# Turning eight score tiles with VectorE's 32x32 blocks and SyncE transfers, and placing the side work anew

## The chip, the cores and the metric

The kernel runs on the 8 cores of one Trainium2 chip. Each core takes two of sixteen graphs and has all of the weights; the cores exchange nothing. The metric is the device time in microseconds (us) of the slowest core, the median over several runs.

## The reference, cut to what matters

The computation is one attention layer over a graph with a residual and a layer norm. `adj` (512x512 per graph, 0 or 1) says which nodes a node may attend to.

```python
q, k, v = heads(x @ Wq), heads(x @ Wk), heads(x @ Wv)      # 8 heads of 32
scores = einsum('bhnd,bhmd->bhnm', q, k) / sqrt(32)
scores = where(adj, scores, -inf)
attn = softmax(scores, axis=-1)                            # (16, 8, 512, 512)
out = relu(einsum('bhnm,bhmd->bhnd', attn, v)) @ Wo
return layernorm(x + out)                                  # x: (16, 512, 256) float32
```

## The kernel before, in words

All orders are written out by hand: each engine runs its own list of instructions, and semaphores tie the lists together. Nothing is reordered by a scheduler.

For each of a core's two graphs (b = 0, 1) there are 32 steps. A step is one head of one tile of 128 nodes: 128 rows of scores against 512 nodes. `place(b, s)` gives the group g (four heads), the tile t and the head h of step s: the head changes fastest, then the tile, then the group, so that a group has 16 steps. Over both graphs a step has the number n = 32b + s. The groups are called first (n 0 to 15), second, third (n 32 to 47) and fourth (n 48 to 63). The text below counts steps of the second graph as s.

One step passes through three engines:

1. TensorE multiplies Q and K of the step into one of three PSUM banks (`scores`, L333, one matmul of 96x512 from `stacks`, issued three steps ahead).
2. VectorE scales the scores, adds the mask and takes the row minimum (`mask_and_min`, L808), into one of eight slots of `probs`.
3. ScalarE takes the exponential and the row sum (L675).
4. TensorE turns the 128x512 tile in four 128x128 transposes (`turn`, L347) into one of two PSUM banks `tr_ps`.
5. The turned tile is copied to `probs_t`: even steps by ScalarE (L685), odd ones by VectorE (L824). VectorE does the copy of step s at the place of mask s+3, ScalarE at the place of exponential s+2.

When all of a group's tiles lie in `probs_t`, `attend` (L408) multiplies them with V in 16 matmuls; for the fourth group this is `attend_part` (L428), in three parts of 2, 1 and 1 tiles. Before it stands `spread_rden` or `spread_part`, which brings the reciprocal row sums into the layout of the result. The result passes through a ReLU on VectorE (L857, or L864 for a part).

Between the steps TensorE has side work at places given by tables of `if s == ...`: the projections to Q and K of the second graph (L353), to V (L385), `attend`, and the output projection of the first graph (L454) and of the second (L478, L484). TensorE runs its list in order; a side job that waits holds all steps behind it.

SyncE issues all loads and stores but one. The 96-row `stacks` are made by 12 SBUF-to-SBUF transfers per group (L262), each of 32 partitions. Its list ends with the second load of x for the residual (L293, after both halves of z are added), and the stores.

Of the kernel before, what the change touches and what calls it, by code (L numbers as in the profile page):

```python
# [21 lines left out]
F32 = mybir.dt.float32  # L22
# [6 lines left out]
P = 128  # L29
# [4 lines left out]
def build(nc, x, x_t, adj, wq, wk, wv, wo, out):  # L34
# [16 lines left out]
    PARTS = ((0, 2), (2, 3), (3, 4))  # L51
    assert (B, NT, DT, HG, NG) == (2, 4, 2, 4, 2)
# [5 lines left out]


    COPIES_A = [n for n in range(B * STEPS) if n % 2 == 0 or n == B * STEPS - 1]  # L60
    COPIES_V = [n for n in range(B * STEPS) if n not in COPIES_A]

# [4 lines left out]
    with ExitStack() as ctx:  # L67
# [19 lines left out]
        xt_hi = sb("xt_hi", [P, B, DT, N], F32R)  # L87
        xt_lo = sb("xt_lo", [P, B, DT, N], F32R)

        qk_parts = sb("qk_parts", [P, NG, 4, N], F32R)  # L90
# [12 lines left out]
        relu_hi, relu_lo = xt_hi[:, 0], xt_lo[:, 0]  # L103
# [13 lines left out]
        out_sb = w_in[:, 0:2].rearrange("p w c d -> p (w c) d")  # L117

# [28 lines left out]
        s_copied_v = sem("s_copied_v")  # L147
        s_av = sem("s_av")
# [44 lines left out]
        STACKED = 3 * 16  # L193

# [22 lines left out]
        q_tile = tr_ps[:, 0, :P]  # L217

# [21 lines left out]
        def _(sp):  # L240
# [11 lines left out]
            def stack(b, g):  # L252
# [7 lines left out]
                for h in range(HG):  # L260
                    for r, parts in enumerate(pairs):
                        sp.dma_start(stacks[r * DK:(r + 1) * DK, :, HG * g + h, :].bitcast(F32),  # L262
                                     qk_parts[h * DK:(h + 1) * DK, g, parts, :].bitcast(F32)
                                     ).then_inc(s_stack[g][h], 16)

# [24 lines left out]
            stack(1, 1)  # L290

# [12 lines left out]
        def _(pe):  # L304
            def side_by_side(t):
# [6 lines left out]
                for n, (qp, kp) in enumerate(((HIGH[0], HIGH[1]), (LOW[0], HIGH[1]), (HIGH[0], LOW[1]))):  # L312
# [7 lines left out]
                    for h in range(HG):  # L320
                        rows = slice(h * DK, (h + 1) * DK)
                        last = pe.matmul(bank(HG * t + h), qk_parts[rows, 0, qp, cols(t)],  # L322
                                         qk_parts[rows, 0, kp, :], start=(n == 0), stop=(n == 2))
# [12 lines left out]
            def turn(b, s):  # L336
                n = STEPS * b + s
                if n == 1:

                    pe.wait_ge(s_masked, HG)  # L340
                if n >= 2 and n % 2 == 0:
                    pe.wait_ge(s_copied_a, upto(COPIES_A, n - 2))
                elif n >= 2:
                    pe.wait_ge(s_copied_v, upto(COPIES_V, n - 2))
                pe.wait_ge(s_exped, n + 1)
                for m in range(NT):
                    last = pe.transpose(tr_ps[:, n % 2, cols(m)], probs[:, n % SLOTS, cols(m)], ident[:])  # L347
                last.then_inc(s_turned, 1)

            def project_qk(b, which, g, dst, cs=range(DT)):  # L350
                for c in cs:
                    for n, (wp, xp) in enumerate(((w_hi, xt_hi), (w_hi, xt_lo), (w_lo, xt_hi))):
                        last = pe.matmul(dst, wp[:, which, c, cols(g)], xp[:, b, c, :],  # L353
# [786 lines left out]
```

## Time and profile before

| what | value |
|---|---|
| median of 3 runs | 104.92 us (104.63 to 105.05) |
| profiled execution | 104.93 us |
| its span (core 6, the slowest) | 103.1 us; all cores 102.1 to 103.1 us |
| TensorE (PE) busy | 94.1 us, 91% of the span |
| VectorE (DVE) busy | 80.3 us, 78% |
| ScalarE (ACT) busy | 77.0 us, 75% |
| GpSimd (POOL) busy | 39.9 us, 39% |
| chain that ended last | PE 73%, DVE 13%, DMA 6% |
| of it `turn` (L347) | 24% |

The span runs from the first to the last instruction; the profiled execution's own time is 1.8 us longer. The busy shares are averages over stages: the start (to about 20 us) is held by loads and the first projections, the middle by the steps, and the end (from about 93 us) by the last output tiles. In the timeline a ScalarE or VectorE instruction is listed with its whole length, while the next may begin up to 0.1 us before it ends, so times from start to start are shorter than the listed means.

### The profile page before, as it was taken

How to read it: one execution, taken by the hardware profiler on the slowest of the kernel's cores; microseconds unless marked ns; L12 is line 12 of the kernel's file. 1: busy time of each engine (PE TensorE's matmuls, PEld its weight loads, DVE VectorE, ACT ScalarE, POOL GpSimd, SP SyncE). 2: the span in 40 equal slices, each digit the busy share in tenths (PEclk: the TensorE clock that was granted, in tenths of full speed). 3: DMA queues.
4: the chain of work that ended last, by engine and by line, in shares of the span. 5: the costliest groups of instructions: out<-in, count | busy, mean ns of one | idle time of the engine just before them, and what ended most of it. 6: DMA issues, size and time to landing. Idle time of an engine off the chain costs nothing.

```text
span 103.1 us, 2249 instructions; the slowest of 8 cores (102.1 to 103.1 us)
## 1 busy us (share of the span) xinstructions
PE 94.1 (91%) x735; PEld 68.5 (66%) x735; DVE 80.3 (78%) x216; ACT 77.0 (75%) x189; POOL 39.9 (39%) x48
## 2 busy tenths in 40 slices
PE   5999989699999999999999999998999999999800
PEld 2366548478999878845599993737993847789500
DVE  1234899999996998948899994969768797788860
ACT  4212389989999999959989999868947597479210
POOL 3000869700000399994399900007200007049900
PEclk9999999999999999999999999999999999999996
DMA  1659968488966980488857880000000071001353
GB/s 44 184 139 274 341 193 203 110 203 203 207 157 140 148 295 25 99 203 203 155 184 176 204 204 2 0 10 0 3 0 0 0 160 50 3 0 35 123 191 68
DMA packets 9372, 12.74 MB, mean 123 GB/s; under 512 B 1168, under 2 KB 4752, under 8 KB 9360
## 3 DMA queue, kind: packets, MB, share of 16 engines
q1 hardware_dynamic: 9216, 12.46, 48.0%
q10 hardware_dynamic: 144, 0.13, 0.5%
q8 instruction: 6, 0.10, 0.4%
q14 instruction: 6, 0.05, 0.3%
HBM read 5.24 MB, written 1.05 MB: 61 GB/s over the span
## 4 chain that ended last, share of the span: by engine, by line
PE 73%; DVE 13%; DMA 6%; issue 2%; SPq 1%; ACT 1%; DVEq 0%
PE tr_ps L347 24%; PE sc_ps L333 12%; PE av_ps L408 11%; DVE probs L808 6%; DMA xt_in<-in_x_t 6%; PE work_ps L353 6%; PE work_ps L385 6%; PE work_ps L454 3%; PE av_ps L428 3%; DVE probs_t L824 2%; DVE mask L814 2%; PE work_ps L363 1%; PE work_ps L395 1%; PE work_ps L444 1%; PE sc_ps L322 1%
## 5 line engine op out<-in xcount | busy, mean ns | idle before, releaser
L675 ACT ACTIVATE probs<-probs,row_min 128x512 f32<-128x512 f32 x64 | 46.2, 724 | 6.4 <-DVE row_min L808 6.2
L808 DVE CUSTOM_DVE_ANT_0 probs<-sc_ps,mask 128x512 f32<-128x512 f32 x62 | 41.9, 683 | 8.2 <-PE sc_ps L333 7.3
L347 PE MATMUL tr_ps<-ident,probs 128*128 128x128 f32 x256 | 38.4, 274 | 1.5 <-DVE probs_t L824 1.3
L347 PEld LDWEIGHTS tr_ps<-ident,probs 128*128 128x128 f32 x256 | 30.8, 140 | 8.1 <-DVE probs_t L824 2.3
L333 PE MATMUL sc_ps<-stacks 96*128 96x512 f32 x56 | 25.6, 457 | 0.0
L685 ACT COPY probs_t<-tr_ps 128x512 f32<-128x512 f32 x33 | 18.9, 574 | 4.4 <-PE tr_ps L347 4.3
L824 DVE COPY probs_t<-tr_ps 128x512 f32<-128x512 f32 x31 | 21.2, 685 | 0.0
L333 PEld LDWEIGHTS sc_ps<-stacks 96*128 96x128 f32 x56 | 10.6, 189 | 6.6 <-issue 5.4
L675 ACT ACTIVATION_READ_ACCUMULATOR probs<-probs,row_min 128x1 f32 x64 | 12.3, 193 | 0.0
L408 PE MATMUL av_ps<-probs_t,v_sb 128*32 128x512 f32 x96 | 11.7, 599 | 0.0
L1017 POOL CAST w_hi<-w_in 128x256 fp32r<-128x256 f32 (+1 forms) x4 | 2.2, 555 | 24.1 <-DMA w_in<-in_L_gnn_Wo 15.1
L1067 POOL CAST xt_hi<-relu_t 128x512 fp32r<-128x512 f32 x3 | 1.8, 616 | 22.6 <-DVE relu_t L857 22.6
L1027 POOL TENSOR_SCALAR mask<-adj_in 128x512 bf16<-128x512 int32 x4 | 7.7, 1936 | 0.3
L493 PE MATMUL sc_ps<-mask 128*128 128x512 bf16 x15 | 5.8, 569 | 1.2 <-DVE mask L922 1.2
L1048 POOL TENSOR_TENSOR qk_parts<-w_in,qk_parts 128x512 fp32r<-128x512 f32 x4 | 5.2, 1290 | 0.3
L808 DVE DVE_READ_ACCUMULATOR2_ANT row_min<- 128x1 f32 x64 | 5.3, 82 | 0.0
L408 PEld LDWEIGHTS av_ps<-probs_t,v_sb 128*32 128x32 f32 x96 | 2.4, 109 | 4.2 <-issue 4.2
L385 PE MATMUL work_ps<-w_hi,xt_hi 128*128 128x256 f32 x16 | 5.1, 318 | 0.0
L1109 POOL TENSOR_SCALAR w_in<-v_sb,mean_var,rstd 128x256 f32<-128x256 f32 x4 | 5.0, 1260 | 0.2 <-POOL rstd L1106 0.2
L493 PEld LDWEIGHTS sc_ps<-mask 128*128 128x128 bf16 x15 | 2.0, 138 | 4.5 <-issue 3.0
L829 DVE TENSOR_TENSOR xt_lo<-xt_in,xt_hi 128x512 fp32r<-128x512 f32 x2 | 1.4, 692 | 4.1 <-ACT xt_hi L690 4.1
L385 PE MATMUL work_ps<-w_lo,xt_hi 128*128 128x256 f32 x16 | 4.5, 282 | 0.0
(139 smaller groups left out, 142.8 us busy)
## 6 DMA issues: line engine op xcount, KB each, us to landing
stacks<-qk_parts SPq DMA_DIRECT2D x48, 128.0 KB, 2.3
xt_in<-in_x_t SPq DMA_DIRECT2D x4, 256.0 KB, 4.5
adj_in<-in_adj SPq DMA_DIRECT2D x4, 256.0 KB, 7.8
adj_in<-in_adj SPq DMA_DIRECT2D x1, 1024.0 KB, 7.8
xt_in<-in_x SPq DMA_DIRECT2D x2, 512.0 KB, 5.0
out<-w_in SPq DMA_DIRECT2D x4, 128.0 KB, 1.8
out<-adj_in SPq DMA_DIRECT2D x3, 128.0 KB, 2.7
w_in<-in_L_gnn_Wq SPq DMA_DIRECT2D x2, 128.0 KB, 5.1
```

Source lines behind the costliest of these rows:

```text
L333: pe.matmul(bank(n), stacks[:, 0, HG * g + h, cols(t)], stacks[:, 1, HG * g + h, :], start=True, stop=True).then_inc(s_scored, 1)
L347: last = pe.transpose(tr_ps[:, n % 2, cols(m)], probs[:, n % SLOTS, cols(m)], ident[:])
L353: last = pe.matmul(dst, wp[:, which, c, cols(g)], xp[:, b, c, :], start=(c == 0 and n == 0), stop=(c == DT - 1 and n == 2))
L385: last = pe.matmul(work_ps[:, bank, i * D:(i + 1) * D], xp[:, b, c, cols(t)], wp[:, 2, c, :], start=(n == 0), stop=(n == 3 * DT - 1))
L408: last = pe.matmul(av_ps[h * DK:(h + 1) * DK, :], v_sb[:, b, m, c0:c0 + DK], probs_t[g][:, h, m, :], start=(m == 0), stop=(m == NT - 1))
L493: pe.matmul(sc_ps[:, 0, :], warm[:, :P], warm, start=True, stop=True)
L675: act.activation(probs[:, s % SLOTS, :], probs[:, s % SLOTS, :], ACT.Exp, bias=row_min[:, s:s + 1], scale=-1.0, accum_out=den[:, g, HG * t ...
L685: act.copy(probs_t[g][:, h, :, cols(t)], tr_ps[:, n % 2, :].rearrange("p (m n) -> p m n", m=NT)).then_inc(s_copied_a, 1)
L808: dve.tensor_tensor_reduce(probs[:, s % SLOTS, :], bank(n), mask[:, t, :], NEG_SCALE, 3.0e38, ALU.add, ALU.min, row_min[:, s:s + 1]).then_ ...
L824: dve.tensor_copy(probs_t[g][:, h, :, cols(t)], tr_ps[:, n % 2, :].rearrange("p (m n) -> p m n", m=NT)).then_inc(s_copied_v, 1)
L1027: start_met(pool.tensor_scalar(mask[:, t, :], adj_in[:, t, :], 0.0, NEG_EDGE, ALU.is_equal, ALU.mult)).then_inc(s_mask, 1)
L1048: pool.tensor_tensor(qk_parts[:, g, LOW[which], :], qk_copy[which], qk_parts[:, g, HIGH[which], :].bitcast(F32), ALU.subtract).then_inc(s_ ...
```

## The change

Eight of the 64 steps are no longer turned by TensorE: the odd heads of tiles 0, 1 and 2 of the third group (s = 1, 3, 5, 7, 9, 11 of the second graph) and of tile 0 of the fourth (s = 17, 19). For these, VectorE transposes the 128x512 tile in 32x32 blocks straight from `probs` (`turn_blocks`, in the place of its copy), and SyncE moves the blocks to their partitions: once all blocks of a group are done, 16 transfers of 32 partitions each (`move_blocks`), those of the third group in runs of 192 numbers, four to a partition, those of the fourth in runs of 64. The copies of other odd heads of these groups go to the same buffers in the same layout. `attend(2)` and `attend_part(0)` wait for the moved blocks (`s_moved`). The two PSUM banks of `turn` alternate over the steps that are still turned.

Room for the blocks is found in `qk_parts` and in parts of `xt_hi`/`xt_lo` that are free by then, which are split by group and by graph for it; the first block of a group waits until the stacks of that group have been made.

The side work stands at other steps on TensorE, ScalarE and VectorE. In the second graph: V's projection at s = 1, 2, 3, 7 (before 0, 2, 4, 5), `attend(1)` whole at 11 (half at 9, half at 13), its ReLU after mask 14 (16), the output projection at 16, 17, 18, 21 (17, 18, 18, 19), `attend(2)` half at 23 and quarters at 25 and 26 (halves at 21 and 24), its ReLU at 29 (27), `attend_part(0)` at 28 (26), the ReLU of that part after mask 31 (29).

Core of the diff (places abridged, renamings of `qk_parts` and `xt_*` left out):

```diff
+    BY_BLOCKS = {2: 3, 3: 1}
+    BLOCKED = [n for n in range(B * STEPS) if n % 2 and n % GS // HG < BY_BLOCKS.get(n // GS, 0)]
+    TURNED = [n for n in range(B * STEPS) if n not in BLOCKED]
+        MOVED = HG * HG * 16
+            def move_blocks(n):
+                sp.wait_ge(s_blocked, upto(BLOCKED, GS * (n + 1) - 1))
+                run = 2 * DK * BY_BLOCKS[n]
+                for shift in range(HG):
+                    for a in range(HG):
+                        c = (a + shift) % HG
+                        to = moved[n].rearrange("p (m a r) -> p m a r", m=NT, a=HG)
+                        of = blocks[n].rearrange("p (m c r) -> p m c r", m=NT, c=HG)
+                        sp.dma_start(to[c * DK:(c + 1) * DK, :, a, :run],
+                                     of[a * DK:(a + 1) * DK, :, c]).then_inc(s_moved[n], 16)
             stack(1, 1)
+            sp.wait_ge(s_av, 1)
+            move_blocks(2)
+            move_blocks(3)
             sp.wait_ge(s_z, 2)
             sp.dma_start(x_res, x_d[1]).then_inc(s_xres, 16)
...
             def turn(b, s):
                 n = STEPS * b + s
+                if n in BLOCKED:
+                    return
...
             def attend(n, ms):
+                    if n == 2:
+                        pe.wait_ge(s_moved[n], MOVED)
...
             def attend_part(p, ms=range(NT)):
                     if p == 0:
                         pe.wait_ge(s_relu, LAST)
+                        pe.wait_ge(s_moved[LAST], MOVED)
...
-                        if s == 21:
+                        if s == 23:
                             attend(2, (0,))
...
-                        if s == 26:
+                        if s == 28:
                             pe.wait_ge(s_z, 2)
                             spread_part(0)
                             attend_part(0)
...
+            def turn_blocks(n):
+                g, t, h = place(n // STEPS, n % STEPS)
+                first = n % GS == 1
+                if first:
+                    for i in range(HG):
+                        dve.wait_ge(s_stack[n // GS - NG][i], 2 * STACKED)
+                dve.wait_ge(s_exped, n + 1)
+                to = blocks[n // GS].rearrange("p (k t h q) -> p h t k q", k=NT * HG, h=2, q=DK)
+                dve.transpose(to[:, h // 2, t], probs[:, n % SLOTS, :].rearrange("p (k q) -> p k q", q=DK)
+                              ).then_inc(s_blocked, 1)
             def copy_turned(b, s):
+                if n in BLOCKED:
+                    turn_blocks(n)
+                    return
```

TensorE's list around `attend(1)` in the second graph before, s = 7 to 10 (`ident,w_in` is the spreading of the second group's reciprocals, `av_ps` the attend, x8 half of it):

```order
L333 MATMUL sc_ps<-stacks 128x512
L347 MATMUL tr_ps<-ident,probs 128x128 x4
L395 MATMUL work_ps<-ident,w_in 128x128 x4
L333 MATMUL sc_ps<-stacks 128x512
L347 MATMUL tr_ps<-ident,probs 128x128 x4
L333 MATMUL sc_ps<-stacks 128x512
L347 MATMUL tr_ps<-ident,probs 128x128 x4
L408 MATMUL av_ps<-probs_t,v_sb 32x512 x8
L333 MATMUL sc_ps<-stacks 128x512
```

The same place in the changed kernel, s = 8 to 12:

```order
L393 MATMUL sc_ps<-stacks 128x512
L410 MATMUL tr_ps<-ident,probs 128x128 x4
L393 MATMUL sc_ps<-stacks 128x512
L458 MATMUL work_ps<-ident,w_in 128x128 x4
L393 MATMUL sc_ps<-stacks 128x512
L410 MATMUL tr_ps<-ident,probs 128x128 x4
L393 MATMUL sc_ps<-stacks 128x512
L473 MATMUL av_ps<-probs_t,v_sb 32x512 x16
L393 MATMUL sc_ps<-stacks 128x512
```

The turns of s = 9 and 11 are gone, and the whole attend stands at s = 11, behind the score of step 14; before, its first half stood at s = 9, behind the score of step 12.

VectorE's list in the same stretch in the changed kernel, masks 13 and 14 (each an ISA pair; the last transposed block is that of s = 11):

```order
L876 ISA probs,row_min<-sc_ps,mask 128x512
L876 ISA row_min 128x1
L876 ISA probs,row_min<-sc_ps,mask 128x512
L876 ISA row_min 128x1
L895 STREAM_TRANSPOSE blocks<-probs 128x16x32
L941 SCALAR_TENSOR_TENSOR relu_t<-av_ps,relu_t 128x512
L876 ISA probs,row_min<-sc_ps,mask 128x512
L876 ISA row_min 128x1
L876 ISA probs,row_min<-sc_ps,mask 128x512
L876 ISA row_min 128x1
L908 COPY probs_t<-tr_ps 128x16x32
```

The same places in the list before:

```order
L808 ISA probs,row_min<-sc_ps,mask 128x512
L808 ISA row_min 128x1
L808 ISA probs,row_min<-sc_ps,mask 128x512
L808 ISA row_min 128x1
L824 COPY probs_t<-tr_ps 128x4x128
L808 ISA probs,row_min<-sc_ps,mask 128x512
L808 ISA row_min 128x1
L808 ISA probs,row_min<-sc_ps,mask 128x512
L808 ISA row_min 128x1
L824 COPY probs_t<-tr_ps 128x4x128
L857 SCALAR_TENSOR_TENSOR relu_t<-av_ps,relu_t 128x512
```

The copies from PSUM are transposes from SBUF now, and the ReLU of `attend(1)` stands ahead of mask 15 where it stood behind mask 16.

The end of SyncE's list in the changed kernel, from the second graph's first stacks (`blocks` are those of the third group, `moved<-qk_parts` those of the fourth):

```order
L306 DMA stacks<-qk_parts 32x2x512 x12
L345 DMA xt_in<-in_x 128x4x256
L306 DMA stacks<-qk_parts 32x2x512 x12
L319 DMA probs_t<-blocks 32x4x192 x16
L319 DMA moved<-qk_parts 32x4x64 x16
L353 DMA xt_in<-in_x 128x4x256
L356 DMA out<-w_in 128x256 x4
L359 DMA out<-adj_in 128x256 x3
L71 UNCONDITIONAL_BRANCH
```

Thirty-two transfers now stand between the last stacks and the second load of x for the residual; before, nothing did.

## Rows read from the trace of the kernel before

**Rows 1.** By stretch: us, busy of PE, PEld, DVE, ACT, POOL; PEclk; DMA share, GB/s.
```profile
19.00:20.00 1.00, 0.20 (x1) 0.00 (x0) 1.00 (x4) 0.93 (x2) 0.98 (x1) 1.00 0.23 47
54.00:60.00 6.00, 6.00 (x49) 5.56 (x48) 5.63 (x16) 5.99 (x16) 4.99 (x5) 1.00 0.84 191
...
66.00:72.00 6.00, 5.58 (x41) 3.14 (x40) 5.11 (x13) 4.78 (x15) 1.90 (x2) 1.00 0.01 4
...
101.00:103.00 2.00, 0.00 (x0) 0.00 (x0) 0.00 (x0) 0.00 (x0) 0.00 (x0) 0.64 0.22 38
```
**Rows 2.** Chain of waits, by time: start, length, what.
```profile
52.01 0.23 PE sc_ps L333
52.25 0.44 PE tr_ps L347 x4
...
62.05 1.85 PE av_ps L408 x16
...
75.96 0.72 PE work_ps L454 x6
...
82.09 0.44 PE work_ps L395 x4
...
84.38 0.43 PE sc_ps L333
...
85.93 0.57 PE work_ps L444 x16
86.50 1.73 PE av_ps L428 x32
...
90.11 0.43 PE sc_ps L484 x2
```
**Rows 3.** Groups by line and shape, 50 to 96 us.
```profile
L808 DVE CUSTOM_DVE_ANT_0 probs<-sc_ps,mask 128x512 f32<-128x512 f32 x31 | 20.8, 680 | 4.1 <-PE sc_ps L333 3.8
```
**Rows 4.** Timeline of ScalarE: start, length, operation.
```profile
54.55 0.71 ACT L675 ACTIVATE probs<-probs,row_min 128x512 f32<-128x512 f32 x1
...
65.29 0.72 ACT L675 ACTIVATE probs<-probs,row_min 128x512 f32<-128x512 f32 x1
...
66.71 0.57 ACT L685 COPY probs_t<-tr_ps 128x512 f32<-128x512 f32 x1
67.18 0.72 ACT L675 ACTIVATE probs<-probs,row_min 128x512 f32<-128x512 f32 x1
```
**Rows 5.** Timeline of VectorE.
```profile
55.03 0.68 DVE L808 CUSTOM_DVE_ANT_0 probs<-sc_ps,mask 128x512 f32<-128x512 f32 x1
...
56.46 0.69 DVE L824 COPY probs_t<-tr_ps 128x512 f32<-128x512 f32 x1
57.06 0.68 DVE L808 CUSTOM_DVE_ANT_0 probs<-sc_ps,mask 128x512 f32<-128x512 f32 x1
...
61.18 0.68 DVE L808 CUSTOM_DVE_ANT_0 probs<-sc_ps,mask 128x512 f32<-128x512 f32 x1
...
61.79 0.69 DVE L808 CUSTOM_DVE_ANT_0 probs<-sc_ps,mask 128x512 f32<-128x512 f32 x1
```
**Rows 6.** Transfers into the stacked Q and K: issue time, and time to landing.
```profile
L262 SPq DMA_DIRECT2D stacks<-qk_parts x48: 592/597/1884, 13.4 to 60.0; - x48
...
DMA to landing us min/median/max: 2.3/2.3/4.0
```
**Rows 7.** SyncE's queue over the span.
```profile
49.05 0.59 SPq L289 DMA_DIRECT2D xt_in<-in_x  x1
52.60 8.02 SPq L262 DMA_DIRECT2D stacks<-qk_parts  x12
81.78 0.37 SPq L293 DMA_DIRECT2D xt_in<-in_x  x1
```
**Rows 8.** Landing of the last load of x, issued at 81.78 us.
```profile
DMA to landing us min/median/max: 5.4/5.4/5.4
```
**Rows 9.** Additions of the residual on VectorE, L893.
```profile
L893 DVE TENSOR_TENSOR adj_in<-sc_ps,xt_in x2: 392/393/394, 92.6 to 95.1; 128x256 f32<-128x256 f32 x2
```

More of the change, by code:

```diff
@@ L57, in build @@
     out_d = out.rearrange("b (t p) d -> b p t d", p=P)
-    COPIES_A = [n for n in range(B * STEPS) if n % 2 == 0 or n == B * STEPS - 1]
-    COPIES_V = [n for n in range(B * STEPS) if n not in COPIES_A]
+    BLOCKED = [n for n in range(B * STEPS) if n % 2 and n % GS // HG < BY_BLOCKS.get(n // GS, 0)]
+    TURNED = [n for n in range(B * STEPS) if n not in BLOCKED]
+    COPIES_A = [n for n in TURNED if n % 2 == 0 or n == B * STEPS - 1]
+    COPIES_V = [n for n in TURNED if n not in COPIES_A]
     def upto(steps, n):
@@ L86, in build @@
         warm = mask[:, NT - 1]
-        xt_hi = sb("xt_hi", [P, B, DT, N], F32R)
-        xt_lo = sb("xt_lo", [P, B, DT, N], F32R)
-        qk_parts = sb("qk_parts", [P, NG, 4, N], F32R)
+        with nc.sbuf_tensor("xt_parts1", [P, 2, DT, N], F32R) as second_parts:
+            pass
+        x_rows = sb("moved3", [P, 4 * N])
+        xt_parts = [sb("xt_parts0", [P, 2, DT, N], F32R), second_parts]
+        xt_hi, xt_lo = [part[:, 0] for part in xt_parts], [part[:, 1] for part in xt_parts]
+        with nc.sbuf_tensor("qk_parts0", [P, 4, N], F32R) as first_parts:
+            pass
+        blocks2 = sb("blocks2", [P, BY_BLOCKS[2], 2 * N])
+        qk_parts = [first_parts, sb("qk_parts1", [P, 4, N], F32R)]
         HIGH, LOW = (1, 2), (0, 3)
@@ L117, in build, with moved_part @@
         out_sb = w_in[:, 0:2].rearrange("p w c d -> p (w c) d")
+        odd_rows = probs_t[0][:, 2:4].rearrange("p h m n -> p (h m n)")
+        ROW = 2 * NT * P
+        blocks = {2: blocks2[:].rearrange("p r n -> p (r n)"),
+                  3: qk_parts[1][:].rearrange("p r n -> p (r n)").bitcast(F32)[:, :ROW * BY_BLOCKS[3]]}
+        MOVED_TILES = {2: NT, 3: 2 if BY_BLOCKS[3] else 0}
+        moved = {2: odd_rows, 3: x_rows[:]}
+        def moved_part(n, h):
+            return moved[n].rearrange("p (m a t h q) -> p h m t a q", m=NT, a=HG, h=2, q=DK)[:, h // 2]
         z = v_sb[:, 0]
@@ L147, in build @@
         s_copied_v = sem("s_copied_v")
+        s_blocked = sem("s_blocked")
+        s_moved = {n: sem(f"s_moved{n}") for n in BY_BLOCKS}
         s_av = sem("s_av")
@@ L321, in side_by_side @@
                         rows = slice(h * DK, (h + 1) * DK)
-                        last = pe.matmul(bank(HG * t + h), qk_parts[rows, 0, qp, cols(t)],
-                                         qk_parts[rows, 0, kp, :], start=(n == 0), stop=(n == 2))
+                        last = pe.matmul(bank(HG * t + h), qk_parts[0][rows, qp, cols(t)],
+                                         qk_parts[0][rows, kp, :], start=(n == 0), stop=(n == 2))
                         if n == 2:
@@ L352, in project_qk @@
                     for n, (wp, xp) in enumerate(((w_hi, xt_hi), (w_hi, xt_lo), (w_lo, xt_hi))):
-                        last = pe.matmul(dst, wp[:, which, c, cols(g)], xp[:, b, c, :],
+                        last = pe.matmul(dst, wp[:, which, c, cols(g)], xp[b][:, c, :],
                                          start=(c == 0 and n == 0), stop=(c == DT - 1 and n == 2))
@@ L384, in project_v @@
                     for xp, wp in ((xt_hi, w_hi), (xt_lo, w_hi), (xt_hi, w_lo)):
-                        last = pe.matmul(work_ps[:, bank, i * D:(i + 1) * D], xp[:, b, c, cols(t)],
+                        last = pe.matmul(work_ps[:, bank, i * D:(i + 1) * D], xp[b][:, c, cols(t)],
                                          wp[:, 2, c, :], start=(n == 0), stop=(n == 3 * DT - 1))
```

198 lines of the change are left out of this document (106 added, 92 removed).

## The prediction

> **What bounds the kernel now.** I read the table by stretch first. TensorE is busy in all of 54 to 60 us and in 5.58 of 6 us of 66 to 72, at a granted clock of 1.00 [rows 1]: it paces the second graph. But ScalarE stands at 5.99 of 6 us in 54 to 60 and VectorE at 5.63; both fall off only later (4.78 and 5.11 in 66 to 72). So a lighter TensorE can gain nothing at once in the first ten steps, where ScalarE is just as full; it gains by being early at the side work, which holds up the other two from about 62 us on. The chain of waits says the same: matmul after matmul, 0.23 us for a score, 0.44 for a turn, 1.85 for half an attend [rows 2]. VectorE's masks waited 3.8 us for scores after 50 us [rows 3]. Then I read SyncE's queue, because the change puts 32 transfers there: it is empty from 60.6 us (52.60 + 8.02) to 81.78 [rows 7].
>
> **TensorE's saving.** Eight turns of 0.44 us go: 3.5 us. The side work keeps its instructions. Each group of attend matmuls makes the next score 0.43 instead of 0.23 us [rows 2]; there is one such group fewer at `attend(1)` and one more at `attend(2)`: nothing. 3.5 us is the ceiling as long as TensorE never waits.
>
> **VectorE and ScalarE.** Eight copies from PSUM become eight transposes from SBUF of the same 512 columns. No row shows one. The nearest is the copy it replaces, 0.60 us from start to start (56.46 to 57.06) [rows 5]; no wider row bounds it, so from below I allow 0.4 us (it reads SBUF, not PSUM, and a gain there would only move the blocks 1 us earlier), from above twice the copy, 1.2 us. I take 0.60, so VectorE's load is unchanged. It gains a little freedom: a block waits for the exponential alone, not for a turn as well.
>
> **When the third group's blocks are done.** VectorE starts mask 5 at 55.03 us [rows 5]; I leave that, since ScalarE held the steps there. Up to the end of mask 14 it has ten masks of 0.61 and four transposes or copies of 0.60: 55.03 + 6.1 + 2.4 = 63.5. The block of s = 11 follows: 64.1. ScalarE allows it: two exponentials and a copy take 1.89 us (65.29 to 67.18), a copy 0.46 [rows 4], so exponential 11 starts near 54.55 + 3.5 x 1.89 + 2 x 0.46 = 62.1. SyncE starts to issue at 64.2.
>
> **How fast SyncE issues.** This is the number on which all hangs. The nearest rows are the transfers into the stacks, also between 32 partitions of SBUF and 32 others: median 0.597 us of issue, twelve in 8.03 us, the last landing 2.3 us after its issue [rows 6, 7]. That is 0.64 us a piece and about 0.38 us extra once in a batch. The other bound is 0.37 us for a load of x into 128 partitions with nothing ahead of it [rows 7]; in the slow direction single issues go up to 1.88 us [rows 6]. A load of x right behind the other batch, at 49.05, took 0.59 [rows 7]. The moved pieces are smaller (98 KB and 33 KB for a transfer, against 131 KB), but the issue is what takes the time, and 32 partitions are what the slow ones have in common. I take 0.64 plus the extra. Sixteen then take 10.6 us: 64.2 to 74.8, the last issued at 74.2 and landed at 76.5.
>
> The Trainium skill ("DMA: Bandwidth & Descriptors", Anatomy of one DMA) gives a transfer, on the queue of GpSimd, about 2.0 us fixed and bytes / 436 GB/s. For 131 KB that is 2.3 us, which is what the row has; for 98 and 33 KB it would be 2.2 and 2.1, an estimate that would bring the two landings 0.1 and 0.2 us earlier.
>
> **When TensorE is at `attend(2)`.** Score 14 stands ahead of the whole `attend(1)` now, and needs mask 11, which ends at 55.03 + 7 x 0.61 + 3 x 0.60 = 61.1. With the score, `attend(1)` starts near 61.4 and takes 2 x 1.85: 65.1. From there to the end of step 23 stand twelve scores (12 x 0.23 + 0.20), ten turns (4.4) and four output tiles of 0.72 [rows 2]: 10.2 us. I add 0.3 for short waits at masks 15 and 16, which now come after the ReLU of `attend(1)`. TensorE arrives at 75.6. It waits until 76.5: 0.9 us.
>
> **When it is at `attend_part(0)`.** From 76.5: half an attend 1.85; step 24 with its late score 0.87; step 25 with spreading and a quarter 0.67 + 0.44 + 0.93; step 26 0.87 + 0.93; step 27 0.87; step 28 0.67 + 0.57 for the spreading [rows 2]. That is 8.7 us, 85.2, with 0.1 for edges 85.3. The fourth group's blocks are done when block 19 is, after mask 22, near 73.5; SyncE is still at the first batch until 74.8, so the second runs behind it: 74.8 to 85.4, the last issued at 84.8, landed at 87.1. TensorE waits 1.8 us. Behind it in its list stand tile 0's output, the turns of 29 to 31 and all of the end.
>
> **The sum.** `attend_part(0)` began at 86.50 and tile 0 ended at 90.54 (90.11 + 0.43) [rows 2]: 4.04 us, of which 1.54 are the steps 27 and 28 (0.43 + 0.44 + 0.23 + 0.44), now in front. What stays is 2.5, and about 0.2 for the ReLU of the part, which no step covers any more. Tile 0 ends at 87.1 + 2.7 = 89.8 instead of 90.5; the rest is the same work. The profiled execution took 104.93 us, as good as the median of 104.92: 104.93 - 0.74 = 104.2 us. So of 3.5 us saved, some 2.7 are given back in two waits for transfers. The waits themselves do not cost clock: at 19 to 20 us TensorE was busy for 0.20 of 1 us and kept a granted clock of 1.00 [rows 1]; it is down (0.64) in 101 to 103 us, where TensorE is idle throughout. The second load of x for the residual is issued at 85.5 instead of 81.78 and lands 5.4 us later [rows 7, 8], at 90.9; VectorE first read it at 92.6 [rows 9], so it stays hidden by 1.7 us.
>
> **The rivals.**
>
> *The transfers are hidden.* If an issue is that of a load of x (0.37, some 0.43 from one to the next), the first batch lands near 73.3 and the second, which then waits for block 19, near 82.5, both before TensorE comes. Arrival at `attend_part(0)` is 85.3 - 0.9 = 84.4, tile 0 ends at 87.1: 3.4 us won, 101.5; with waits that I can't see 101.8 us. It decides below 0.55 us from issue to issue. For it: smaller pieces, an empty queue. Against it: no stack transfer took less than 0.592 us of issue, not even the first of the batch at 52.60, which found an empty queue [rows 6, 7]. 27%.
>
> *Slower issues.* The second landing is 64.2 + 31 issues + 3.1 us, so each 0.01 us of an issue moves the end by 0.31 us. A moved transfer has 128 pieces where one into the stacks has 64. If that makes it 0.75 us, the second landing is at 90.5, 3.4 us later: 107.6 us, slower than before. The two kernels are even at 0.664 us, only 0.02 above what I take; at 1.0 it would be 115. For it: the piece counts. Against it: x's load has 512 pieces and the shortest issue. 17%.
>
> *Transposes cost double.* At 1.2 us six of them, less what VectorE idles there, push block 11 by 3.4 us, and both landings with it: 107.6 us, again slower than before. It decides from 0.15 us more than a copy. For it: it is another operation, with its result in strips of 32. Against it: the copy, the mask and the ReLU over 512 columns all take the same. 9%. The Trainium skill ("VectorE: DVE Perf Modes", The three transpose paths) has 311 ns for 128x128 in bf16; four such would be 1.24 us as an estimate, and the sum by it is this rival's. "Vector Engine (DVE) Microarchitecture Reference" says one element per cycle and lane, by which it would be the copy's 0.60.
>
> *No change.* The gain goes in waits for masks and exponentials between 65 and 85 us, with VectorE at 5.1 of 6 us already: 104.9 us. 7%.
>
> **How the numbers follow.** The forecast has 40%; with 0.02 us of error in the pace its own range is 103.2 to 105.4, and about 20 of the 40 lie more than 0.5% (0.5 us, what a measurement of this kernel can tell) below 104.9, 14 within, 6 above. Hidden transfers: 27, all faster. Slower issues: 17, of which 15 slower and 2 within. Double transposes: 9, slower. No change: 7, within. Faster 0.47, same 0.23, slower 0.30. For 8 in 10 the range leaves out the far end of the slow cases and the best of the hidden one: 101.6 to 107.7.
>
> **What would show it.** TensorE should reach `attend(2)` near 75.6 us and `attend_part(0)` near 85.3, each with a wait ended by a transfer (0.9 and 1.8 us); SyncE's queue should show 32 issues of 0.60 us from 64.2 to 85.4; a transpose should take 0.6 to 0.7 us. Where the issues are below 0.5 us, or the waits are missing, the first rival holds; where block 11 ends after 65 us, VectorE was mis-sized. If turns wait for ScalarE in 66 to 75 us, my arrivals are too early and the transfers matter less.

## The result and the profile after

The changed kernel takes 106.87 us (106.36 to 111.59, 4 runs), the kernel before 104.82 us beside it. The ratio is 1.018 (95% interval 1.011 to 1.024): slower, by 1.9 us, where 104.2 us was forecast. Single executions run several per cent long; ratios and differences, here and below, leave them out, and for the changed kernel the mean of the other three is 106.70 us.

The profiled execution is the one of 111.59 us, so it is read core by core. Span and mean granted clock of some cores:

```profile
core 0: 102.9 us, clock 1.000
...
core 2: 109.8 us, clock 0.963
core 3: 105.3 us, clock 0.978
core 4: 105.3 us, clock 0.987
...
core 7: 103.4 us, clock 0.997
```

Core 0 has a mean clock of 1.000 and the shortest span of the eight, 102.9 us; in the other three executions the slowest cores have spans of 104.6 to 105.5 us. The other cores here, on both dies, lie above core 0 by up to 7 us. First core 0 alone. Table by stretch (busy time of PE, PEld, DVE, ACT, POOL; clock; DMA share; GB/s):

```profile
48.00:54.00 6.00, 6.00 (x47) 3.63 (x40) 3.98 (x11) 4.24 (x12) 5.72 (x4) 1.00 0.93 241
54.00:60.00 6.00, 5.15 (x39) 4.55 (x38) 6.00 (x18) 5.97 (x16) 2.46 (x3) 1.00 0.90 210
```

Against [rows 1], TensorE's load has fallen in 54 to 60 us from 6.00 to 5.15 of 6, as wanted, and ScalarE (5.97) and VectorE (6.00) are full: they set the pace now. In 48 to 54 us ScalarE and VectorE are busy for only 4.24 and 3.98 us. The same stretch of the kernel before:

```profile
48.00:54.00 6.00, 6.00 (x48) 4.09 (x41) 5.26 (x15) 5.73 (x16) 3.25 (x3) 1.00 0.72 173
```

There they were at 5.73 and 5.26. With the first graph's places as before (third group in blocks, an experiment below) they are back at 5.73 and 5.17:

```profile
48.00:54.00 6.00, 6.00 (x44) 3.83 (x38) 5.17 (x14) 5.73 (x15) 2.94 (x3) 1.00 0.58 163
```

So the idle time comes with the first graph's new places. In core 0 half of its `attend` stands at 47.3 us, and VectorE waits 2.05 us for the score behind it.

TensorE's timeline in core 0 (start, length, operation, idle time before it and what ended it); x32 is a whole attend, x16 half of one:

```profile
62.39 0.63 PE L410 MATMUL tr_ps<-ident,probs 128*128 128x128 f32 x4 [0.35 <-ACT probs L741]
...
63.19 3.64 PE L473 MATMUL av_ps<-probs_t,v_sb 128*32 128x512 f32 x32
69.80 0.66 PE L410 MATMUL tr_ps<-ident,probs 128*128 128x128 f32 x4 [0.52 <-DVE probs_t L908]
...
78.45 1.92 PE L473 MATMUL av_ps<-probs_t,v_sb 128*32 128x512 f32 x16
...
88.29 0.38 PE L494 MATMUL av_ps<-probs_t,v_sb 128*32 128x256 f32 x1 [0.96 <-DMA moved<-qk_parts]
```

The forecast had `attend(1)` start at 61.4; it starts at 63.2, right behind the turn of step 10, which waited for its exponential. `attend(2)` starts at 78.45 without a wait for transfers, 2.9 us later than the arrival forecast for it (75.6). From one to the other pass 15.3 us where 14.2 were forecast: turns now wait for VectorE's copies (0.52 us at 69.80, 0.22 at 77.87). `attend_part(0)` starts at 88.3, after 0.96 us of waiting for the second batch.

VectorE in the same core (mask 5, the transpose of step 11, the ReLU of `attend(1)`):

```profile
55.69 0.65 DVE L876 CUSTOM_DVE_ANT_0 probs<-sc_ps,mask 128x512 f32<-128x512 f32 x1
...
64.19 0.71 DVE L895 STREAM_TRANSPOSE blocks<-probs 128x512 f32<-128x512 f32 x1
66.96 0.69 DVE L941 SCALAR_TENSOR_TENSOR relu_t<-av_ps,relu_t 128x512 f32<-128x512 f32 x1 [2.07 <-PE av_ps L473]
```

Mask 5 starts at 55.69, not at 55.03 as in [rows 5]; the last block of the third group is done at 64.9, not 64.1; and VectorE then has nothing for 2.07 us, until the whole `attend(1)` is over. All six transposes of this group:

```profile
L895 DVE STREAM_TRANSPOSE blocks<-probs x6: 708/708/709, 55.1 to 64.2; 128x512 f32<-128x512 f32 x6
```

A transpose takes 708 ns as listed and 0.63 us from start to start (55.06 to 55.69), against 0.60 for the copy it replaces [rows 5]. The Trainium skill ("Vector Engine (DVE) Microarchitecture Reference", The reshape front-end and per-opcode configuration) says that the 32x32 transpose keeps up one element per cycle and lane; the trace agrees in that it costs what the copy costs. The estimate of 1.24 us in the prediction, worked out from the 311 ns of the Trainium skill ("VectorE: DVE Perf Modes", The three transpose paths), is not borne out.

SyncE's queue in core 0, and then in core 2, the slowest:

```profile
64.97 11.58 SPq L319 DMA_DIRECT2D probs_t<-blocks  x16
76.59 10.27 SPq L319 DMA_DIRECT2D moved<-qk_parts  x16
86.90 0.59 SPq L353 DMA_DIRECT2D xt_in<-in_x  x1
```

```profile
65.14 12.45 SPq L319 DMA_DIRECT2D probs_t<-blocks  x16
77.63 11.79 SPq L319 DMA_DIRECT2D moved<-qk_parts  x16
```

Most issues are 0.60 us, 0.64 from start to start, as forecast from [rows 6, 7]. But a few take 0.8 to 2.1 us: one of 1.55 in core 0, and four in core 2, among them the 1.69 at 73.3 and the last, of 2.11, at 87.3. The first batch takes 11.6 to 12.5 us over the eight cores, the second 10.0 to 11.9, where I had 10.6 for both. The landing follows the issue as forecast. KB (of 1024 bytes, so that 96.0 are the 98 KB of the text) and median us to landing are

```profile
probs_t<-blocks SPq DMA_DIRECT2D x16, 96.0 KB, 2.2
...
moved<-qk_parts SPq DMA_DIRECT2D x16, 32.0 KB, 1.9
```

so 2.2 and 1.9 us. The Trainium skill ("DMA: Bandwidth & Descriptors", Anatomy of one DMA) gives, for GpSimd's queue, a fixed 2.0 us and bytes over 436 GB/s; the estimate from it is 2.2 and 2.1, near both.

Core 2 reaches `attend_part(0)` at 88.2 us and waits until 92.8, 4.6 us. That wait, the same wait in core 4, and core 3's wait at `attend(2)`:

```profile
92.84 0.60 PE L494 MATMUL av_ps<-probs_t,v_sb 128*32 128x256 f32 x1 [4.62 <-DMA moved<-qk_parts]
```

```profile
90.48 0.38 PE L494 MATMUL av_ps<-probs_t,v_sb 128*32 128x256 f32 x1 [2.72 <-DMA moved<-qk_parts]
```

```profile
80.23 3.58 PE L473 MATMUL av_ps<-probs_t,v_sb 128*32 128x512 f32 x16 [1.65 <-DMA probs_t<-blocks]
```

Every core but core 0 waits for the first batch, six of them 0.4 to 0.6 us and core 3 1.65; for the second all wait but core 3, 0.9 to 4.6 us. Core 2 by stretch:

```profile
84.00:90.00 6.00, 4.22 (x43) 2.40 (x39) 5.07 (x18) 3.47 (x10) 2.74 (x4) 1.00 0.23 42
90.00:96.00 6.00, 3.16 (x32) 1.59 (x32) 0.00 (x0) 1.31 (x5) 5.24 (x5) 0.62 0.54 158
96.00:103.00 7.00, 7.00 (x77) 5.79 (x71) 3.46 (x11) 3.00 (x6) 0.00 (x0) 0.84 0.05 19
```

Behind the wait TensorE runs at half the clock (0.62 in the mean of 90 to 96). A part of 1.73 us [rows 2] takes 3.6 us there. Core 3's half of an attend takes 3.58 us in place of 1.92 behind a wait of 1.65 us, and core 4 keeps 1.00 behind one of 2.72. From the start of `attend_part(0)` to the end of the core pass 14.6 to 14.8 us in the four cores that run this stretch at full clock (0, 3, 4 and 7), and 16.0 to 17.0 in those whose clock fell (1, 2, 5 and 6).

### The profile page after: what moved, and what is told of

Its sections match the earlier page's. It is cut to its first block, busy times and chain, and to the rows that moved or that the text cites. A ratio compares the mean times of both kernels' runs of the same rounds, so it can differ in the third digit from the quotient of the medians.

```text
span 109.8 us, 2216 instructions; the slowest of 8 cores (102.9 to 109.8 us)
## 1 busy us (share of the span) xinstructions
PE 94.9 (86%) x703; PEld 66.4 (60%) x703; DVE 79.7 (73%) x216; ACT 76.7 (70%) x189; POOL 39.7 (36%) x48
## 4 chain that ended last, share of the span: by engine, by line
SPq 34%; PE 34%; DMA 9%; DVE 9%; issue 7%; POOL 4%; POOLq 0%; DVEq 0%
SPq L319 19%; SPq L306 15%; PE sc_ps L559 5%; DMA moved<-qk_parts 5%; PE tr_ps L410 5%; DMA w_in<-in_L_gnn_Wo 5%; PE av_ps L494 4%; PE av_ps L473 4%; DVE probs L876 3%; PE sc_ps L393 3%; PE work_ps L426 2%; DVE blocks L895 2%; PE work_ps L448 2%; POOL qk_parts L1132 1%; PE sc_ps L550 1%
## 5 line engine op out<-in xcount | busy, mean ns | idle before, releaser
L410 PE MATMUL tr_ps<-ident,probs 128*128 128x128 f32 x224 | 34.0, 275 | 3.0 <-DVE probs_t L908 1.3
L410 PEld LDWEIGHTS tr_ps<-ident,probs 128*128 128x128 f32 x224 | 26.8, 141 | 10.5 <-issue 2.7
L393 PE MATMUL sc_ps<-stacks 96*128 96x512 f32 x56 | 24.9, 450 | 0.1
L908 DVE COPY probs_t<-tr_ps 128x512 f32<-128x512 f32 x21 | 14.4, 685 | 1.8 <-PE tr_ps L410 1.8
L393 PEld LDWEIGHTS sc_ps<-stacks 96*128 96x128 f32 x56 | 10.4, 189 | 6.4 <-issue 3.6
L1151 POOL CAST xt_parts<-relu_t 128x512 fp32r<-128x512 f32 x3 | 1.8, 616 | 24.8 <-DVE relu_t L941 24.7
L494 PE MATMUL av_ps<-probs_t,v_sb 128*32 128x128 f32 (+1 forms) x48 | 4.7, 392 | 4.6 <-DMA moved<-qk_parts 4.6
L787 ACT COPY relu_t<-work_ps 128x128 f32<-128x128 f32 (+1 forms) x3 | 0.9, 302 | 11.0 <-PE work_ps L510 11.0
L448 PE MATMUL work_ps<-w_hi,xt_parts 128*128 128x256 f32 x32 | 6.5, 295 | 0.0
L494 PEld LDWEIGHTS av_ps<-probs_t,v_sb 128*32 128x32 f32 x48 | 2.4, 129 | 6.1 <-issue 6.1
L416 PE MATMUL work_ps<-xt_parts,w_hi 128*128 128x512 f32 x16 | 5.6, 428 | 0.0
L473 PEld LDWEIGHTS av_ps<-probs_t,v_sb 128*32 128x32 f32 x96 | 2.5, 108 | 4.9 <-issue 4.0
```

The source lines that it names most:

```text
L393: pe.matmul(bank(n), stacks[:, 0, HG * g + h, cols(t)], stacks[:, 1, HG * g + h, :], start=True, stop=True).then_inc(s_scored, 1)
L410: last = pe.transpose(tr_ps[:, k % 2, cols(m)], probs[:, n % SLOTS, cols(m)], ident[:])
L448: last = pe.matmul(work_ps[:, bank, i * D:(i + 1) * D], xp[b][:, c, cols(t)], wp[:, 2, c, :], start=(n == 0), stop=(n == 3 * DT - 1))
L473: last = pe.matmul(av_ps[h * DK:(h + 1) * DK, :], v_sb[:, b, m, c0:c0 + DK], turned(n, h, m, 0, NT), start=(m == 0), stop=(m == NT - 1))
L494: last = pe.matmul(av_part(p)[h * DK:(h + 1) * DK], v_sb[:, 1, m, c0:c0 + DK], turned(LAST, h, m, *PARTS[p]), start=(m == 0), stop=(m == N ...
L908: dve.tensor_copy(turned_to(n), tr_ps[:, TURNED.index(n) % 2, :].rearrange("p (m a q) -> p m a q", m=NT, a=HG)).then_inc(s_copied_v, 1)
```

## The experiments

Times are medians, with the kernel before beside them at 104.8 us in each set. The starting theory (A): the places cost VectorE and ScalarE idle time, and the end is set by the core whose second batch lands last, whose clock may then fall. Rivals: the places are the whole loss (B), or they are good and the transfers eat the gain (C); the fall of the clock has nothing to do with the wait (E).

**Places alone, transfers left out, one group alone**

The new places with no step in blocks:

```diff
-    BY_BLOCKS = {2: 3, 3: 1}
+    BY_BLOCKS = {2: 0, 3: 0}
```

> The new places of the side work alone: no step is turned in blocks, no transfers, all 64 steps by TensorE. Theory A (the loss sits in the wait for transfers and in the clock that falls in it): this is near the kernel before, 104.5 to 106 us, somewhat slower than before since the whole of attend(1) at one step idles VectorE and ScalarE for 2 us, but it has no slow cores: all cores' spans within 1 us. Rival B (the places are what makes it slow): 106.5 us or more, with no transfer in it. Rival C (the places are good and the transfers eat the gain): 104 us or less.

Measured: 106.42 us, ratio 1.015 (1.011 to 1.019). The places alone cost 1.6 us: more than the 106 us at most that theory A allowed, and just under the 106.5 of rival B. The cores' spans lie 2.3 us apart, where theory A had 1. TensorE's attends:

```profile
65.75 3.64 PE L474 MATMUL av_ps<-probs_t,v_sb 128*32 128x512 f32 x32
...
81.44 1.92 PE L474 MATMUL av_ps<-probs_t,v_sb 128*32 128x512 f32 x16
```

The same with all blocks, but the transfers left out:

```diff
-            move_blocks(2)
-            move_blocks(3)
...
-                to = blocks[n // GS].rearrange("p (k t h q) -> p h t k q", k=NT * HG, h=2, q=DK)
+                to = moved[n // GS].rearrange("p (k t h q) -> p h t k q", k=NT * HG, h=2, q=DK)
```

> The changed kernel with the 32 transfers left out: VectorE writes its blocks straight to where they would be moved to, and they stay on their partitions, so the weights of eight steps are not at their places in the product. Same turns saved, same places. Theory A: TensorE reaches attend(2) near 78.3 us as in the changed kernel and attend_part(0) near 87, never waits there, no core's clock falls; 103.0 to 104.0 us, so that the whole gain without transfers is about 1 us and not 3.4. Rival (my own first sum): 101.5 us. Rival B: as slow as the changed kernel, 106 us.

Measured: 103.96 us, ratio 0.992 (0.989 to 0.995).

```profile
63.18 3.64 PE L470 MATMUL av_ps<-probs_t,v_sb 128*32 128x512 f32 x32
...
78.22 1.92 PE L470 MATMUL av_ps<-probs_t,v_sb 128*32 128x512 f32 x16
...
86.45 0.64 PE L507 MATMUL work_ps<-ident,rden 128*32 128x128 f32 x16
```

TensorE reaches `attend(2)` at 78.2 and goes into `attend_part(0)` at 86.9 without a wait: the arrival is late on its own account, no transfer has a part in it. Between the two kernels lie 2.5 us, at `attend(2)` 3.2: with the places held, eight turns of 0.44 us are worth 2.5 us of the time.

Only the third group in blocks, one batch of transfers, and all 16 steps of the fourth turned by TensorE:

```diff
-    BY_BLOCKS = {2: 3, 3: 1}
+    BY_BLOCKS = {2: 3, 3: 0}
```

> Only the third group's six steps in blocks: one batch of 16 transfers, the wait at attend_part(0) is gone and two turns are back (0.9 us of TensorE). Theory A: the second batch, which starts only when the first has been issued, is what the slowest core waits for; without it 103.8 to 105 us, no fall of the clock. Rival D (the wait for the first batch at attend(2) is the one that counts): 105.5 us or more.

Measured: 104.47 us, ratio 0.9965 (0.994 to 0.999). No core of its trace waits for a transfer. The changed kernel, with the fourth group's two blocks and their batch, is 2.2 us slower than this one although two turns (0.9 us) are gone. So the first batch hurts little, the second does. It follows that neither B nor C holds: the changed kernel is the kernel before + 1.6 (places) - 2.5 (turns) + 2.7 (transfers) = +1.9 us, before rounding.

**Keeping TensorE busy in the wait**

```diff
-                        pe.wait_ge(s_moved[LAST], MOVED)
+                        pe.wait_ge(s_moved[LAST], MOVED // 2)
+                        for i in range(8, 15):
+                            pe.wait_ge(s_each[i], 16)
+                            pe.matmul(av_ps[:], warm[:, :P], warm, start=True, stop=True)
+                        pe.wait_ge(s_each[15], 16)
```

> The changed kernel with one small matmul of 512 columns on TensorE (its result overwritten) after the landing of each of transfers 8 to 14 of the second batch, so that the wait before attend_part(0) is broken into pieces of about 0.7 us. Theory A: cores that waited 3 to 5 us keep the granted clock at 1.00 behind it; the slow runs of 110 us go, median 105.5 to 106.3 us. Rival E (the fallen clock is a separate state of the die and not made by the wait): the clock still falls to 0.5 in some cores and the times spread as before, 106.4 to 111 us.

Measured: 106.72 us (105.87 to 107.75), ratio 1.016 (1.008 to 1.024), against 1.018 for the changed kernel. No difference that can be told, and inconclusive on the clock: in the four runs no core's mean clock is under 0.987, but in three of the four runs of the changed kernel neither. Nothing shows that those lose clock, as the kernel before has means from 0.981 up; what is left for them to lose is the wait itself. This kernel's trace shows how large that is with a second batch of 10.0 to 10.9 us: `attend_part(0)` begins at 88.0 to 89.3 us over the cores, against 85.5 to 86.9 with the transfers left out.

**Where the places cost**

The first graph's places as before, everything else as in the kernel without blocks:

```diff
-                        if s == 27:
+                        if s == 25:
                             attend(0, (0,))
-                        if s == 28:
+                        if s == 25:
                             attend(0, (1,))
...
-                        if s == 11:
+                        if s == 13:
                             copy_qk(0, 1)
```

> No blocks (as e1_places), and the first graph's side work back at its places of before; the second graph's stays at the new ones. e1_places was 1.6 us over the kernel before. Theory A: at mask 5 of the second graph the changed kernel was 0.6 us later than before, so the first graph's places are worth about 0.6 us and the second's about 1.0: 105.6 to 106.0 us. Rival: all of it comes from the second graph (attend(1) whole at one step, attend(2) and attend_part(0) later): 106.3 us or more. Other rival: all from the first: 104.8 us.

Measured: 105.67 us, ratio 1.009 (1.005 to 1.012). The first graph's places cost 0.75 us, the second's 0.9, near theory A's 0.6 and 1.0.

The same, with the third group in blocks:

```diff
     BY_BLOCKS = {2: 3, 3: 0}
...
-                        if s == 27:
+                        if s == 25:
                             attend(0, (0,))
```

> Only the third group's blocks (as e3_third, 104.47 us), first graph's places as before. If the 0.6 us of the first graph's places carries through: 103.7 to 104.1 us. Rival: steps are held by ScalarE from 54 us on, or by the first batch's landing near 78 us, so an earlier start of the second graph is lost: 104.3 to 104.6 us.

Measured: 103.96 us, ratio 0.9915 (0.989 to 0.9945). Of the first graph's 0.75 us, 0.5 come through, and this kernel beats the one before.

That kernel with `attend(1)` in two halves again:

```diff
-                        if s == 11:
+                        if s == 9:
                             attend(1, (0,))
...
-                        if s == 11:
+                        if s == 13:
                             attend(1, (3,))
...
-                        if s == 14:
+                        if s == 16:
                             relu(1)
```

> e6_third_first with attend(1) in two halves at s = 9 and 13 again and its ReLU behind mask 16, as before, instead of whole at 11. Theory A: the whole attend idles VectorE for 2.1 us and ScalarE behind it, and TensorE waits for them later, so two halves give 0.3 to 1 us: 103.0 to 103.7 us. Rival: the extra late score (0.2 us) and a later attend cost as much as the idling: no change from e6_third_first.

Measured: 104.75 us, ratio 0.9995 (0.996 to 1.003): 0.8 us worse, where I expected 0.3 to 1 us better. The attends, and TensorE's wait at the output projection (engine, line, what it waited for, us, times, longest):

```profile
60.77 1.92 PE L474 MATMUL av_ps<-probs_t,v_sb 128*32 128x512 f32 x16
...
65.59 1.92 PE L474 MATMUL av_ps<-probs_t,v_sb 128*32 128x512 f32 x16
...
79.41 1.92 PE L474 MATMUL av_ps<-probs_t,v_sb 128*32 128x512 f32 x16 [0.52 <-DMA probs_t<-blocks]
```

```profile
PE work_ps L522 <- POOL xt_parts L1155: 1.0, 1, 1.0
```

The ReLU now comes late for the output projection, which stands at s = 16: TensorE waits 1.0 us for GpSimd's split of it, and then 0.5 us for the first batch. So the two halves weren't tried alone, but together with a ReLU that is too late for its reader; that VectorE idles for 2.1 us behind the whole attend is measured, what it would be worth to avoid it is not.

**The queue**

Half of the second batch issued by GpSimd, everything else as in the changed kernel:

```diff
-            move_blocks(3)
+            move_blocks(3, (0, 1))
...
             widen(2)
+            pool.wait_ge(s_blocked, len(BLOCKED))
+            for shift in (2, 3):
+                for a in range(HG):
...
+                    pool.dma_start(to[c * DK:(c + 1) * DK, :, a, :run],
+                                   of[a * DK:(a + 1) * DK, :, c]).then_inc(s_moved_p, 16)
```

> The changed kernel with eight of the second batch's sixteen transfers issued by GpSimd, which is idle from 73 to 84 us, and eight by SyncE. Theory A: SyncE's queue is what makes the second landing late, 16 issues of 0.60 us and more behind the first batch; now the second batch lands near 83 to 85 us, ahead of TensorE's arrival at 87, and the time is that of e2_stay plus the first batch's wait: 104.0 to 104.7 us. Rival F (the transfers themselves or GpSimd's issues are slow, 1 us each, or they hold back the split of the ReLU on GpSimd): 106 us or more.

Measured: 104.77 us, ratio 0.996 (0.992 to 1.000). Core 0, SyncE's queue and then GpSimd's:

```profile
65.04 11.76 SPq L320 DMA_DIRECT2D probs_t<-blocks  x16
76.84 5.15 SPq L320 DMA_DIRECT2D moved<-qk_parts  x8
```

```profile
76.39 4.59 POOL L1192 DMA_DIRECT2D moved<-qk_parts  x8 [3.47 <-DVE qk_parts L897]
```

Eight issues of GpSimd take 4.59 us, 0.57 each, no more than SyncE's, and both queues are through by 82 us. No core's TensorE waits for the second batch any more, and 2.3 us come back (ratio 1.018 to 0.996).

Both good edits together, all eight steps in blocks (the first graph's places as in the experiment above):

> All eight steps in blocks, the second batch shared between SyncE and GpSimd (as e8_shared, 104.77 us), first graph's places as before. If both gains add as they did for the third group (0.5 us): 103.9 to 104.4 us, as good as e6_third_first (103.96) but not better, since the first batch's late issues hold it. Rival G (two turns more saved, 0.9 us, now come through): 103.0 to 103.5 us, faster than e6_third_first.

Measured: 103.66 us (103.37 to 103.95), ratio 0.990 (0.987 to 0.9925). It is the fastest kernel of this study, 1.1 us under the kernel before, and 0.3 us under the one with the third group alone, whose interval (0.989 to 0.9945) overlaps with this one's. It came out under the forecast 103.9; the rival's 103.0 to 103.5 is missed as well. The waits from 60 us on in the slowest core that have to do with the attends:

```profile
DVE relu_t L943 <- PE av_ps L474: 2.1, 1, 2.1
...
DVE relu_t L950 <- PE av_ps L496: 1.6, 2, 1.0
```

No transfer is among them (of the other cores one waits 0.3 us for the first batch); the longest that is left is VectorE's 2.1 us behind the whole `attend(1)`.

Four steps in blocks in place of six, their batch begun earlier:

```diff
-    BY_BLOCKS = {2: 3, 3: 0}
+    BY_BLOCKS = {2: 2, 3: 0}
```

> e6_third_first with only tiles 0 and 1 of the third group in blocks: four steps instead of six, so 0.9 us more of turns, but the batch of transfers starts four steps earlier, near 61 us, and lands near 75. Theory A: the first batch's landing near 78.3 us just meets TensorE in e6_third_first, so there is little wait to win and two turns to lose: 104.3 to 104.8 us. Rival (the first batch is still waited for in the slowest core): 103.5 to 103.9 us.

Measured: 105.27 us, ratio 1.005 (1.0025 to 1.0075). Two more turns on TensorE, 0.9 us, cost 1.3 us; I had 0.3 to 0.8. The batch began between 59.0 and 61.1 us and took 10.4 to 10.7 in every core, without long issues, but the slowest core of the kernel with six had shown no wait for its batch either, so there was nothing to win by being early.

Six more transfers in front of the second batch:

```diff
+                if n == 3:
+                    for i in range(6):
+                        sp.dma_start(...)    # 32 partitions of a block to a spare buffer
```

> The changed kernel with six more transfers of the second batch's kind, to a spare buffer, in front of it: the suspected cost made larger. Theory A: SyncE's queue sets the end, 0.64 us a transfer: 6 x 0.64 = 3.9 us, so 110.7 us if the clock stays. The wait at attend_part(0) is then 5 us or more in every core, and by theory A the granted clock falls to 0.5 behind it in every core and costs 2 to 3 us more: 112.5 to 114 us. Rival E (the clock's fall is a state of the die, not the wait's doing): 110.7 us, clocks at 1.00. Rival F (the queue is not what is waited for): below 108.5 us.

Measured: 112.53 us (112.33 to 113.01), ratio 1.074 (1.070 to 1.078). SyncE's queue in the slowest core, TensorE's wait, and the table by stretch behind it:

```profile
77.56 3.82 SPq L318 DMA_DIRECT2D spare<-qk_parts  x6
81.42 10.60 SPq L324 DMA_DIRECT2D moved<-qk_parts  x16
```

```profile
93.49 0.61 PE L499 MATMUL av_ps<-probs_t,v_sb 128*32 128x256 f32 x1 [5.35 <-DMA moved<-qk_parts]
```

```profile
90.00:93.00 3.00, 0.00 (x0) 0.00 (x0) 0.00 (x0) 1.23 (x4) 2.82 (x4) 0.88 0.22 46
93.00:96.00 3.00, 2.51 (x24) 1.35 (x28) 0.00 (x0) 0.00 (x0) 2.32 (x2) 0.50 0.59 94
96.00:99.00 3.00, 3.00 (x19) 1.88 (x12) 0.42 (x1) 0.00 (x0) 0.00 (x0) 0.50 0.76 260
```

Some cores' span and mean clock:

```profile
core 0: 110.5 us, clock 0.964
...
core 5: 107.8 us, clock 0.972
...
core 7: 109.1 us, clock 0.960
```

Six transfers take 3.82 us here (3.7 to 4.7 over the cores), and the kernel is 5.9 us slower than the changed one. The remaining 2 us are the clock: all eight cores, on both dies, have a mean of 0.957 to 0.972 in the profiled execution and of at most 0.984 in the others, and from the start of `attend_part(0)` to the end of the core pass 16.2 to 17.2 us, where cores at full clock took 14.6 to 14.8. That speaks against E: behind waits of 4.6 us and more the clock is down in every core. In the profiled execution of the changed kernel cores 0 and 7, with waits of 1.0 and 0.9 us at `attend_part(0)`, kept 1.00, and cores 1 and 2, with 3.5 and 4.6 us, fell. In between the length alone does not decide: there waits of 1.65, 2.8 and 2.9 us (cores 3, 6 and 5) were followed by 0.50 and one of 2.7 (core 4) was not. The Trainium skill ("TensorE: Matmul & The Clock Gate", The HAM clock gate) says that the clock is granted to a busy array and taken from an idle one; the rows agree, 0.50 right behind 5.35 idle us.

**Blocks alone**

All side work at its places of before, in both graphs:

```diff
-                        if s == 23:
+                        if s == 21:
                             attend(2, (0,))
...
-                        if s == 28:
+                        if s == 26:
                             pe.wait_ge(s_z, 2)
                             spread_part(0)
                             attend_part(0)
```

> All eight steps in blocks with every piece of side work at its place in the kernel before: blocks alone. attend(2) stands at s = 21 and attend_part(0) at 26, so both come earlier to the same landings near 78.3 and 88 to 89 us, and the steps 27 and 28 are no longer ahead of the second. Theory A: waits of about 2 and 3 us, 106.5 to 108 us, no better than the changed kernel in spite of cheaper places. Rival B (the places are the whole loss): 104.5 us or less.

Measured: 107.17 us, ratio 1.025 (1.020 to 1.030).

```profile
78.75 1.92 PE L473 MATMUL av_ps<-probs_t,v_sb 128*32 128x512 f32 x16 [2.64 <-DMA probs_t<-blocks]
...
88.54 0.38 PE L494 MATMUL av_ps<-probs_t,v_sb 128*32 128x256 f32 x1 [1.23 <-DMA moved<-qk_parts]
```

Without the later places TensorE waits 2.64 us in this core (core 1) for the first batch and 1.23 for the second, whose cover (two steps) is gone. Core 0, the other of the two slowest, waited about as long, and its clock fell:

```profile
78.79 2.81 PE L473 MATMUL av_ps<-probs_t,v_sb 128*32 128x512 f32 x16 [2.54 <-DMA probs_t<-blocks]
```

The same holds for two more cores, behind waits of 1.9 and 2.4 us, and not for the other four (1.6 to 2.3 us). The three no longer wait for the second batch. So blocks alone lose 2.4 us, the places alone 1.6, both together 1.9: each is bad alone, and the later places of `attend(2)` and `attend_part(0)` take back a part of what the transfers cost.

| kernel | us | ratio to before |
|---|---|---|
| places alone | 106.42 | 1.015 |
| blocks alone | 107.17 | 1.025 |
| both (the change) | 106.87 | 1.018 |
| both, transfers left out | 103.96 | 0.992 |
| both, six transfers more | 112.53 | 1.074 |
| both, second batch shared | 104.77 | 0.996 |
| third group only, new places | 104.47 | 0.9965 |
| third group only, first graph's old places | 103.96 | 0.9915 |
| shared, first graph's old places | 103.66 | 0.990 |

## Why the prediction was wrong, point by point

- **Where `attend(1)` starts: wrong, and the first cause of it.** "Score 14 stands ahead of the whole `attend(1)` now, and needs mask 11, which ends at ... 61.1" looked at one of two things ahead of it in TensorE's list. The turn of step 10 stands there as well and needs exponential 10; ScalarE was full, and the turn came at 62.4. `attend(1)` starts at 62.1 to 63.3 us over the cores with the new places and the third group in blocks, and at 61.3 to 62.9 with the first graph's old places, so some 0.8 of the 1.8 us belong to the next point. I had ScalarE's pace in the sum, but only for block 11.
- **"Side work keeps its instructions" and so costs nothing: wrong.** I priced the moved places by the penalties of TensorE's own matmuls (nothing) and not by whom they leave idle. They cost 1.6 us (places alone): 0.75 in the first graph, where I had left mask 5 at 55.03 and it came at 55.69, and 0.9 in the second, where `attend(1)` as one piece leaves VectorE idle for 2.07 us and turns wait for its copies afterwards. That this piece makes up the 0.9 is not shown, since the halves were tried with a late ReLU only.
- **The saving of 3.5 us with everything passed on: too large.** With the places held, it is 2.5 us (transfers left out against places alone). Without transfers the sum gave 101.5 us and the chip 103.96. I had named "no change" as a rival, with the gain lost in waits between 65 and 85 us; the loss was of that kind, with more behind it.
- **The transfers' price of 2.7 us: met by the 2.7 measured, partly by luck, since the course was another.** Pace (0.64 us from start to start), landing (2.2 and 1.9 us) and queueing of the second batch behind the first were right. The arrivals were later than forecast, which hid most of the first wait (0.9 us forecast; none in core 0, 0.4 to 0.6 in six others), and single long issues of 0.8 to 2.1 us made the first batch longer, 11.6 to 12.5 us instead of 10.6. That is not one core's bad luck: it took 10.6 to 12.6 us over all cores of the experiments with six steps in blocks. The second batch began and landed later for it, and the second wait was 0.9 to 4.6 us in seven cores, where 1.8 was forecast.
- **"The waits themselves do not cost clock": wrong for the long ones.** I had taken a gap of 0.8 us as proof for gaps of 2 us and more. With six more transfers every core loses 1.4 us or more to the clock, and the profiled execution of the changed kernel had half the clock behind a wait in five cores. In its other three executions, from which the 106.70 us come, no core's mean clock is under 0.988, so nothing shows that this step made the forecast miss.
- **VectorE's transposes: right** (0.63 us against 0.60); the rival that they cost double fell. The rival "slower issues" had its effect through a few long issues and not through the pace, which stayed at 0.64.
- **The load of x behind the transfers** was issued at 86.9 in core 0 (forecast 85.5), and nothing shows a wait for it.

By the terms: forecast -3.5 + 0 + 2.7, with rounding -0.7; measured -2.5 + 1.6 + 2.7, with rounding +1.9. The two terms that failed are the saving, 1.0 us too large, and the moved places, put at nothing and worth 1.6.

What stays open: why single issues take up to 2.1 us (they come in most batches, those into the stacks too, where the longest was 1.88 [rows 6], but not in the batch of four steps that began at 59 to 61 us); what decides whether the clock falls behind a wait of 1.6 to 2.9 us; and what `attend(1)` in halves would give with a ReLU early enough.

## What to carry to other kernels

A shift of side work on the bounding engine is not free because its instructions stay the same: look at every instruction ahead of it in that engine's list, at what each waits for, and at who idles while it runs. A batch of small transfers on one queue costs its count times the issue, here 0.64 us apiece, and the batch behind it waits for all of it; sharing it with an idle queue gave back 2.3 of the 2.7 us here. Price it for the slowest of the eight cores. A wait of some microseconds on TensorE costs its own length and can cost the clock as well, here 1.2 to 2.4 us more.

## What of the hardware I had not expected

- GpSimd issued SBUF-to-SBUF transfers as fast as SyncE did (0.57 against 0.64 us a piece), without slowing the SyncE half (5.0 to 5.2 us for eight over the cores).
- The issue of a transfer of 32 partitions takes 0.60 us whether it moves 131, 98 or 33 KB, in 64 or 128 pieces; but one to four of the 32 took 0.8 to 2.1 us (cores 0 and 2).
- A wait of 1 us on TensorE left the granted clock at 1.00; all of 4.6 us and more were followed by stretches at 0.50, in which the matmuls took up to twice as long. Between 1.6 and 2.9 us it went either way: down behind 1.65, 1.91 and 2.40, not behind 2.64 and 2.72.
